# First stage of a four-layer transformer kernel: zeroing first, root behind the scores, distances by ScalarE, loads split, orders new

### What does this kernel compute?

```python
N = layernorm
x = x + window_attention(ctx, N(x), lens, pt, W_a, W_c)            # the stage that is changed
x = x + layer_norm(N(x) + experts8(N(x)), gamma, beta)             # top 2 of 8 experts, gelu
x = x + heads_attention(N(x), ctx, tau, delta, ...)                # three times in all, 16 heads
x = x + experts16_and_shared(N(x), ...)
x = x + heads_attention(...); x = x + experts8(N(x), ...)
x = x + heads_attention(...); x = x + experts8(N(x), ...)

def window_attention(enc, q, src_len, p_t, W_a, W_c):              # q is N(x), 128 x 128 a sequence
    start, end = max(p_t - 16, 0), min(p_t + 16, src_len)
    mask = (idx < start) | (idx > end)                             # idx: the 120 keys
    score = where(mask, -1e9, q @ W_a @ enc.T)
    align = softmax(score) * exp(-(idx - p_t) ** 2 / 128)
    return tanh(concat([align @ enc, q]) @ W_c.T)
```

### Which lines change?

- `zero_values` (the zeroing of `vaug` by GpSimd) comes first among GpSimd's ordered steps, where it stood behind the roots, distances and `turn_rows`.
- `window_apply` only takes the mean off x and no longer waits for the root. The root scales the scores in `window_shift`, the gauss factors in a new step `window_gauss` of VectorE (variance times root times gauss, since the tanh scales by the root once more), and the tanh by ScalarE's scale.
- GpSimd's `window_gauss` (difference, then product) is gone: ScalarE takes Square and then Exp, for each group.
- The mask is multiplied by 1e30 in an instruction of its own, and `wa` comes out negated, so that the shift is one scalar_tensor_tensor of scores, root and mask.
- `window_keys` is split by group. The load of `first` is split by what needs it (context and identity; places; `waT` on SyncE's queue; `wcT`), each with its own semaphore. `heads0` is issued ahead of `keyrows`, and the first expert layer's weights come in five parts (1, 1, 2, 2, 2 experts) in place of four of two.
- The table of costs and arrivals, the warm rule before the first expert layer and all of `URGENCY` are new, so the order of every engine's steps is new in the later layers too. Their computation is the same.

```diff
-MOE_PARTS = 4
+MOE0_FROM = (0, 1, 2, 4, 6, E8)
...
-    add("pool", "zero_values", cost=2.74, after=[("pool", "window_gauss")], rank=9)
-    turned_rows = add("pool", "turn_rows", cost=0.3, after=[arrive["first"]], rank=5)
-    blocks = add("vector", "key_blocks", cost=0.75, after=[arrive["first"]], rank=3)
+    add("pool", "zero_values", cost=2.74, after=[arrive["start"]], rank=0)
+    turned_rows = add("pool", "turn_rows", cost=0.3, after=[arrive["ctx"]], rank=5)
+    blocks = add("vector", "key_blocks", cost=0.55, after=[arrive["ctx"]], rank=9)
...
             room = begin - max(at, free_from + 0.2)
-            if room > WARM_GAP:
-                out += [("warm", turn)] * (int((room - 0.2) / WARM) if turn >= 0 else int((room - 0.2) / 0.3) if at > 5.0 else int((room + 0.2) / FIRST_WARM))
+            if turn >= 0 and room > WARM_GAP:
+                out += [("warm", turn)] * int((room - 0.2) / WARM)
+            elif turn < 0 and at > 4.0 and room > SHORT_GAP:
+                out += [("warm", turn)] * int((room - 0.05) / 0.25)
+            elif turn < 0 and at < 4.0:
+                out += [("warm", turn)] * int((room + 0.2) / FIRST_WARM)
...
         def _(sp):
             sp.dma_start(x[:, :], t["x"]).then_inc(s["x_in"], 16)
+            load(sp, first, "first", FIRST["waT"].start, FIRST["waT"].stop, "wa_in")
             sp.dma_start(lens_i[:, :], t["lens"]).then_inc(s["lens_in"], 16)
+            load(sp, heads[0], "heads0", HEADS["wk"].start, HEADS_N, "heads_in0")
+            expert = MOE_N // E8
+
+            def experts_in(n):
+                load(sp, moeA, "moe0", MOE0_FROM[n] * expert, MOE0_FROM[n + 1] * expert, f"moe0_in{n}")
+
+            experts_in(0)
             load(sp, keyrows, "keyrows", TAU_AT, KEYROWS_N, "keyrows_in")
             load(sp, keyrows, "keyrows", 0, GK, "keyrows_in")
-            load(sp, heads[0], "heads0", HEADS["wk"].start, HEADS_N, "heads_in0")
-            part = MOE_N // MOE_PARTS
-            load(sp, moeA, "moe0", 0, part, "moe0_in0")
+            experts_in(1)
...
-            def window_gauss():
-
-                pool.wait_ge(s["first_in"], 16 * 2)
-                pool.tensor_tensor(by(gauss[:, :], G), over(first[:, FIRST["iota"]], G), bcast(first[:, FIRST["pt"]], KEYS),
-                                   ALU.subtract).then_inc(s["gauss_distance"], 1)
-                pool.wait_ge(s["gauss_distance"], 1)
-                pool.tensor_tensor(gauss[:, :], gauss[:, :], gauss[:, :], ALU.mult).then_inc(s["gauss_arg"], 1)
-
...
         def _(act):
-            load(act, first, "first", FIRST["ctxT"].start, FIRST_N, "first_in")
-            load(act, first, "first", FIRST["waT"].start, FIRST["waT"].stop, "first_in")
+            load(act, first, "first", FIRST["ctxT"].start, FIRST["ident"].stop, "ctx_in")
+            load(act, first, "first", FIRST["iota"].start, FIRST_N, "places_in")
             load(act, first, "first", FIRST["wcT"].start, FIRST["wcT"].stop, "wc_in")
...
-            def window_gauss():
-                act.wait_ge(s["gauss_arg"], 1)
-                act.activation(gauss[:, :], gauss[:, :], ACT.Exp, scale=-1.0 / DEV_POW).then_inc(s["gauss_ready"], 1)
+            def window_gauss(g):
+                cols = slice(g * KEYS, (g + 1) * KEYS)
+                act.wait_ge(s["places_in"], 16)
+                act.activation(gauss[:, cols], first[:, FIRST["iota"]], ACT.Square, bias=first[:, FIRST["pt"]][:, g:g + 1], scale=-1.0).then_inc(s["gauss_arg"], 1)
+                act.wait_ge(s["gauss_arg"], g + 1)
+                act.activation(gauss[:, cols], gauss[:, cols], ACT.Exp, scale=-1.0 / DEV_POW).then_inc(s["gauss_ready"], 1)
...
                 act.wait_ge(s["mix_ps"], g + 1)
-                act.activation(tok(mixed, g), ps_sum[g], ACT.Tanh).then_inc(s["mixed_ready"], 1)
+                act.wait_ge(s["window_rstd"], g + 1)
+                act.activation(tok(mixed, g), ps_sum[g], ACT.Tanh, scale=rstd["window"][:, g:g + 1]).then_inc(s["mixed_ready"], 1)
...
             def window_apply(g):
-                normalise("window", g, [g], x_of, lambda g: tok(xw, g), "xw_ready")
+
+                dve.wait_ge(s["window_var"], g + 1)
+                dve.tensor_scalar(tok(xw, g), x_of(g), mv["window"][:, g, 0:1], None, ALU.subtract).then_inc(s["xw_ready"], 1)
...
                 link(dve.scalar_tensor_tensor(outside[:, cols], pos, w_hi[:, g:g + 1], outside[:, cols], ALU.is_gt, ALU.max))
+                link(dve.tensor_scalar(outside[:, cols], outside[:, cols], MASKED, None, ALU.mult))
+
+            def window_gauss(g):
+
+                cols = slice(g * KEYS, (g + 1) * KEYS)
+                dve.wait_ge(s["gauss_ready"], g + 1)
+                dve.wait_ge(s["window_rstd"], g + 1)
+                dve.tensor_scalar(gauss[:, cols], gauss[:, cols], mv["window"][:, g, 1:2], rstd["window"][:, g:g + 1], ALU.mult,
+                                  ALU.mult).then_inc(s["gauss_scaled"], 1)
 
             def window_shift(g):
                 cols = slice(g * KEYS, (g + 1) * KEYS)
                 dve.wait_ge(s["window_ps"], g + 1)
-                link(dve.scalar_tensor_tensor(align[:, cols], outside[:, cols], MASKED, ps_win[g][:, 0:KEYS], ALU.mult, ALU.subtract))
+                dve.wait_ge(s["window_rstd"], g + 1)
+                link(dve.scalar_tensor_tensor(align[:, cols], ps_win[g][:, 0:KEYS], rstd["window"][:, g:g + 1], outside[:, cols], ALU.mult, ALU.add))
```

More of the change, by code:

```diff
@@ L83, in steps @@
     arrive = {}
-    for name, at in (("start", 0.9), ("x", 3.3), ("first", 5.3), ("wc", 6.3), ("lens", 5.0), ("keyrows", 7.2), ("heads0", 9.4), ("moe0", 13.2), ("small", 14.3), ("b2", 14.5),
-                     ("moe1", 16.8), ("moe2", 20.0), ("moe3", 23.5), ("wq0", 25.7), ("heads1", 25.9), ("heads2", 28.3), ("gated", 36.3), ("wq1", 36.5), ("wq2", 39.2), ("moeB", 51.0)):
+    for name, at in (("start", 0.9), ("x", 3.5), ("ctx", 4.4), ("wa", 4.4), ("places", 4.6), ("wc", 5.4), ("lens", 4.6), ("heads0", 7.6), ("moe0_0", 9.1), ("keyrows", 9.8), ("moe0_1", 11.2),
+                     ("small", 11.9), ("b2", 12.1), ("moe0_2", 15.2), ("moe0_3", 18.4), ("moe0_4", 21.8), ("wq0", 24.0), ("heads1", 25.9), ("heads2", 28.3), ("gated", 36.3), ("wq1", 36.5),
+                     ("wq2", 39.2), ("moeB", 51.0)):
@@ L86, in steps @@
         arrive[name] = add("dma " + name, "arrive", name, cost=at)
[L89 to L93, removed]
+    tables = add("vector", "window_tables", cost=0.3, after=[arrive["places"], arrive["lens"]], rank=0)
@@ L94, in steps @@
     x_done, tanh, turned = {}, {}, {}
-    wv = add("tensor", "window_values", cost=0.7, after=[arrive["first"], arrive["wc"]], rank=1)
+    wv = add("tensor", "window_values", cost=0.55, after=[arrive["ctx"], arrive["wc"]], rank=1)
     wvc = add("scalar", "window_values", cost=0.34, after=[wv])
+    exps = []
     for g in range(G):
[L98 to L113, removed]
@@ L116, in steps @@
[L116 to L120 removed]
+        r = 0 if g == 0 else 5
+        stats = add("vector", "window_stats", g, cost=0.45, after=[arrive["x"]], rank=r)
@@ new lines, in steps @@
+        root = add("pool", "window_root", g, cost=0.55, after=[stats])
+        wa = add("tensor", "window_keys", g, cost=0.3, after=[arrive["ctx"], arrive["wa"]], rank=r)
+        wac = add("scalar", "window_keys", g, cost=0.2, after=[wa], rank=r)
+        apply_ = add("vector", "window_apply", g, cost=0.27, after=[stats], rank=r)
+        front = add("tensor", "window_front", g, cost=0.15, after=[apply_, arrive["ctx"]], rank=r)
+        fc = add("scalar", "window_front", g, cost=0.18, after=[front], rank=r)
@@ new lines, in steps @@
+        sc = add("tensor", "window_scores", g, cost=0.33, after=[fc, wac], rank=r)
+        mix = add("tensor", "window_mix_x", g, cost=0.25, after=[fc, arrive["wc"]], rank=r + 1)
+        mask = add("vector", "window_mask", g, cost=0.85, after=[tables], rank=r)
+        gauss = add("scalar", "window_gauss", g, cost=0.45, after=[arrive["places"]], rank=r)
+        sg = add("vector", "window_gauss", g, cost=0.26, after=[gauss, root], rank=r)
+        sm = add("vector", "window_shift", g, cost=0.58, after=[sc, mask, root], rank=r)
@@ new lines, in steps @@
+        ex = add("scalar", "window_exp", g, cost=0.45, after=[sm], rank=r)
+        al = add("vector", "window_align", g, cost=0.45, after=[ex, sg], rank=r)
+        at = add("tensor", "window_align", g, cost=0.15, after=[al], rank=r)
+        turned[g] = add("scalar", "window_align", g, cost=0.18, after=[at], rank=r)
+        mx = add("tensor", "window_mix", g, cost=0.23, after=[turned[g], wvc, mix], rank=r)
+        tanh[g] = add("scalar", "window_tanh", g, cost=0.18, after=[mx, root], rank=r)
@@ L134, in keys_and_values @@
     def keys_and_values(w, last, free):
-        last = add("tensor", "keys", w, cost=0.845, after=[k_pair[w], arrive["first"], last], rank=3)
+        last = add("tensor", "keys", w, cost=0.845, after=[k_pair[w], arrive["ctx"], last], rank=3)
```

(60 more changed lines are left out.)

297 lines of the change are left out of this document (141 added, 156 removed).

### What does the profiler show before the change?

One profiled execution on the slowest core, in us unless ns is written; L12 is line 12 of the kernel. 1 busy time (PEld: TensorE's weight loads), 2 busy tenths in 40 slices (PEclk: granted clock), 3 DMA queues, 4 the chain that ended last, 5 costly groups with the idle time before them and its releaser, 6 DMA issues.

```text
span 174.2 us, 4842 instructions; the slowest of 8 cores (171.7 to 174.2 us)
## 1 busy us (share of the span) xinstructions
PE 161.8 (93%) x1850; PEld 150.2 (86%) x1850; DVE 87.6 (50%) x271; ACT 87.6 (50%) x239; POOL 43.4 (25%) x127
## 2 busy tenths in 40 slices
PE   7939999999999889988999999999999899999993
PEld 7838899999986778877789999999998799999992
DVE  3875521463637894877775625426244471541211
ACT  2316966466585238045409474664557419434240
POOL 1962752421005522123018300330001500012000
PEclk9996999999999999999999999999999999999998
DMA  5999999999209980000000000000000000000000
GB/s 137 241 293 350 319 339 331 353 357 331 109 0 354 316 290 13 2 4 0 4 0 0 4 4 0 0 6 0 4 0 6 0 0 4 0 4 15 0 4 15
DMA packets 3366, 18.33 MB, mean 105 GB/s; under 512 B 512, under 2 KB 1680, under 8 KB 2448
## 3 DMA queue, kind: packets, MB, share of 16 engines
q1 hardware_dynamic: 2912, 17.57, 31.6%
q10 hardware_dynamic: 432, 0.45, 0.8%
HBM read 17.89 MB, written 0.13 MB: 103 GB/s over the span
## 4 chain that ended last, share of the span: by engine, by line
PE 78%; DVE 11%; issue 5%; ACT 3%; POOL 1%; DVEq 0%; ACTq 0%; POOLq 0%
PE psH L1204 29%; PE psY L1204 28%; PE psS L1204 17%; DVE m_pad L1084 3%; DVE outside L1028 2%; PE psM L1204 1%; PE psH L1433 1%; DVE rden L1093 1%; DVE gated_h L1177 1%; DVE gated_h L1169 1%; ACT hT L950 1%; ACT probs L899 1%; ACT keys_of L890 1%; PE psS L1281 1%; PE psS L1309 0%
## 5 line engine op out<-in xcount | busy, mean ns | idle before, releaser
L950 ACT ACTIVATE hT<-psH,small 128x128 f32<-128x128 f32 x128 | 36.6, 372 | 22.4 <-PE psH L1204 18.4
L1204 PE MATMUL psY<-moeA,hT 128*128 128x128 f32 x256 | 35.0, 278 | 1.1 <-DVE x L1146 0.6
L1204 PE MATMUL psH<-xnT,moeA 128*128 128x128 f32 x256 | 34.9, 277 | 0.4 <-ACT xnT L844 0.4
L1204 PEld LDWEIGHTS psY<-moeA,hT 128*128 128x128 f32 x256 | 31.2, 191 | 2.0 <-ACT hT L946 0.8
L1204 PEld LDWEIGHTS psH<-xnT,moeA 128*128 128x128 f32 x256 | 31.4, 192 | 0.9 <-ACT xnT L844 0.6
L1146 DVE SCALAR_TENSOR_TENSOR x<-psY,comb,x 128x128 f32<-128x128 f32 x32 | 11.2, 349 | 30.5 <-PE psY L1204 27.4
L741 POOL TENSOR_TENSOR rstd_experts<-mv_experts,half 128x1 f32<-128x1 f32 x8 | 4.5, 561 | 57.7 <-DVE mv_experts L999 57.7
L1204 PE MATMUL psY<-moeB,hT 128*128 128x128 f32 x128 | 18.4, 280 | 0.0
L946 ACT ACTIVATE hT<-psH 128x512 f32<-128x512 f32 x16 | 9.5, 596 | 16.8 <-PE psH L1204 16.8
L1204 PE MATMUL psH<-xnT,moeB 128*128 128x128 f32 x128 | 17.6, 277 | 0.0
L1204 PEld LDWEIGHTS psY<-moeB,hT 128*128 128x128 f32 x128 | 15.9, 192 | 0.8 <-issue 0.2
(11 more groups left out here) (174 smaller groups left out, 238.1 us busy)
## 6 DMA issues: line engine op xcount, KB each, us to landing
moeA<-in_moe SPq DMA_DIRECT2D x4, 1024.0 KB, 12.5
moeB<-in_moe SPq DMA_DIRECT2D x1, 4096.0 KB, 35.6
moeA<-in_moe SPq DMA_DIRECT2D x1, 4096.0 KB, 15.7
gated_w<-in_gated SPq DMA_DIRECT2D x1, 1920.0 KB, 23.9
heads<-in_heads SPq DMA_DIRECT2D x3, 516.0 KB, 17.1
heads<-in_heads SPq DMA_DIRECT2D x3, 256.0 KB, 23.9
first<-in_first ACTq DMA_DIRECT2D x1, 245.0 KB, 3.2
small<-in_small SPq DMA_DIRECT2D x1, 188.5 KB, 9.6
```

The source lines that it names most:

```text
L950: last = act.activation(dst[:, cols], bank[:, cols], ACT.Relu if i == 2 else ACT.Gelu, bias=b1)
L1204: return pe.matmul(o, l, r, start=start, stop=stop)
```

### How fast was the old version?

| | |
|---|---|
| time, median of 3 runs | 176.64 us (175.45 to 196.97) |
| the profiled execution, its own time | 176.12 us |
| span of its slowest core, from first to last instruction | 174.2 us |
| spans of the 8 cores | 171.7 to 174.2 us |
| busy of that core's span: PE, DVE, ACT, POOL | 93%, 50%, 50%, 25% |
| DMA | 18.33 MB, mean 105 GB/s |

### Faster or slower?

Faster: a run takes 0.69% less time than it did.

| | before | after |
|---|---|---|
| median of 20 runs | 176.25 us (174.88 to 199.08) | 174.67 us (173.94 to 175.90) |
| ratio, with its 95% interval | | 0.9931 [0.9907, 0.9955] |
| span of the slowest core, profiled execution | 174.2 us | 172.2 us |
| mean of the eight cores' spans, same execution | 172.6 us | 171.2 us |
| busy: PE, DVE, ACT, POOL | 93%, 50%, 50%, 25% | 94%, 50%, 54%, 24% |

The kernel became 0.7% faster, about 1.2 us, where 3.9 us were forecast. The ratio leaves out a few executions that were disturbed on one die, such as the one of 199.08 us.

The account below looks back on a forecast made before the run. Time was taken as the first stage's length plus nearly fixed TensorE work. Savings 2.1 + 0.6 + 1.0 + 0.5 - 0.3 = 3.9 us, counted from the profiled 176.1 us, gave 172.2 us, range 170.4 to 174.7 us.

Parts of the forecast that it names:

- The zeroing holds VectorE back: First stage, group 1's mask: it ran 2.72 us, as long as GpSimd's zeroing; zeroing at the start saves about 2.1 us.
- Keys and values fall into the waits: Before the experts, begun 1.8 us after their input was ready: keys and values move into the first group's waits, about 1 us.
- The root beside transpose and scores: First stage: normalising waited for the root from 4.46 to 5.07 us; running it beside transpose and scores saves about 0.6 us.
- Loads that land by need: First-stage loads: landing by need, together with the keys split by group, gives perhaps 0.5 us.
- The experts overtake their weights: First expert layer: experts started earlier overtake their weights, one part of the case for about 175 us.
- the way to the other side: Crowded VectorE and ScalarE, late gelu table, overtaken weights: only 2.1 us gained, part lost later; about 175 us, within 2% (0.39).
- The new order of the later layers is neutral: Later layers: their new order of steps was taken as neutral, within 1 us either way.
- The 0.3 us put against the change: VectorE: one more mask multiplication, the gauss scaling and perhaps held first memsets cost together about 0.3 us.

### Why was the prediction wrong?

The main cause of the measured outcome: the whole gain comes from moving GpSimd's zeroing to the start, which frees VectorE and keeps TensorE's clock up, and the rest of the change gives more than half of it back, mainly by loads that land later. With the zeroing alone moved the kernel took 172.69 us (ratio 0.9818 [0.9771, 0.9865]); the whole change took 174.67 us (0.9931 [0.9907, 0.9955]). The 2.0 us between them come from the new loads together with two missing warm multiplications of zeros: with the old loads and 10 in place of 8 warm multiplications, and all else of the change kept, it took 172.59 us.

Point by point, as the prediction put it:

- **The zeroing holds VectorE back, 2.1 us.** Right in mechanism. The second mask fell from 2.72 to 0.27 us when only GpSimd's order was changed. The 2.1 us were those of the slowest core; over the eight cores the mask had taken 1.97 us in the mean, so 1.7 us went. The Trainium skill's page "SBUF — State Buffer", section "SBUF: two separate sides", calls the port pair of VectorE and GpSimd an exclusive lock held for a whole instruction, so that the loser blocks fully; the trace agrees: before, the mask ended 0.07 to 0.08 us behind the end of a zeroing on each of the eight cores (10.64 and 10.56 us on the slowest).
- **Keys and values fall into the waits, 1 us.** This step had the wrong mechanism, and its size came out by luck: it and the zeroing, 3.1 us together, stand against 3.3 us for the move alone (176.03 to 172.69). The prediction took the 1.8 us between the ready expert input and the first expert multiplication for keys and values that TensorE had been kept from doing earlier. They stood at the same place in TensorE's order when the zeroing alone was moved. What had made them late on the slowest core was the clock: behind TensorE's wait for the mask the granted clock stood at 0.50 to 0.60 from 12 to 15 us on five of the eight cores, and the key multiplications took 1.81 us on the slowest core in place of 0.98. From the transpose of the first alignment to the first expert multiplication the three cores at the full clock took 4.14 to 4.15 us before, the same as all eight after the move; the five took 5.08 to 5.34 us. Over 152 core executions of before, the 87 with a lowered mean clock were 1.7 us longer (173.35 against 171.64 us), and the slowest of eight is the time. I read the clock of the page's 40 slices, where this dip is a single 6, and went past it.
- **The root beside transpose and scores, 0.6 us.** The root did leave the path, but it was worth nearly nothing. With the loads and the warming of before, the first expert multiplication came at 13.42 us in the mean, against 13.83 us with the zeroing alone moved, so the whole new order of the first stage brought 0.4 us there. Nothing of it reached the end (172.59 against 172.69 us). In the profiled executions 0.4 us were lost between the first expert multiplication and the second group's first out multiplication (19.0 us in place of 18.7), where three cores waited 0.2 to 0.5 us for expert weights, and 0.3 us behind that (137.9 us in place of 137.6). The cause of these losses beyond the weights was not isolated.
- **Loads that land by need, 0.5 us gained.** This step failed, in its sign. Putting the old loads back into the changed kernel made it 1.2 us faster (173.45 us, ratio 0.9871 [0.9830, 0.9911], which just touches that of the whole change). I took a finer cut of a load to be an earlier landing. But `heads0` and the first expert part were now issued half a microsecond earlier, and `wcT`, 128 KB, landed 6.1 to 6.7 us after its issue on five of the eight cores; TensorE, which executes in order, stood before it on these for 1.0 to 2.0 us. Before, it had landed after 4.0 to 5.8 us, and with the old loads put back it landed after 3.9 to 5.5 us. The Trainium skill's page "DMA: Bandwidth & Descriptors", section "Queues, rings and completion order", says that each DMA engine goes round among the queues that have work for it, packet by packet. By that rule large loads on SyncE's queue take turns from the small one on ScalarE's. The trace fits, with the DMA engines fully busy (a share of 1.05 on core 5 from 7 to 9 us, and `wcT` landing near 8 us), but no run here shows the turns themselves, nor which of the loads in front did it.
- **What the prediction left out: the warming.** The diff changes the rule for warm multiplications, and the plan comes to 8 ahead of the first stage in place of 10. I did not speak of it. With the old loads, two more took the time from 173.45 to 172.59 us; with the zeroing alone moved, two fewer took it from 172.69 to 173.65 us. The intervals overlap in both pairs; that the steps are of one size in two kernels, and that cores which multiply at half the rate beyond 8 us come and go with them, is what I rely on. With the new loads kept, two more brought 0.3 us (174.36 us), inside the intervals.
- **The experts overtake their weights.** It stood there as the way to the other side, with 175 us, and this is where the time came out, but it is a small part of the reason. With no wait for weights beyond the first two experts the kernel took 174.23 us, 0.4 us less.
- **The new order of the later layers is neutral, within 1 us.** Right: with the old order from 29.4 us of the plan on it took 174.59 us. The part from the second group's first out multiplication on was 137.7 us with the old order and 137.9 us with the new.

The sum was thus 3.3 us for the zeroing, of which a good part is the clock, in place of 3.1 for zeroing, keys and values; nearly nothing for the root in place of 0.6; and about minus 2 for loads and warming in place of plus 0.5. The 0.3 us put against the change for VectorE's added work were not measured by themselves.

### What carries over to other kernels?

When a change bundles several ideas, price each against the queue it shares: cutting loads finer and putting some of them earlier can be paid for by a load that now shares its time with them, and an engine that executes in order turns one late small load into a stop of everything. Where the time is that of the slowest of eight cores, look at the spread as well as the mean: here the first expert multiplication of the best variants lies within about 0.5 us over the cores, that of the whole change within 2.7 us. And fillers placed by a plan are work too: they keep the rate up when the plan is right, and stand in the way (1.32 us in front of a ready transpose) when a load is late.

### What did the runs show of the hardware that I had not expected?

- Three zeroings of 120x1024 in a row on GpSimd, 0.95 us each, held a 128x120 tensor_scalar of VectorE over more than one of them. On two cores it was let in only behind the third (2.51 and 2.72 us in place of 0.28), on the other six behind the second (1.34 to 1.91 us). GpSimd's arithmetic costs the same operation less: 0.60 us beside a 128x240 tensor_tensor.
- The granted clock can be written as 1.00 while TensorE works at half the rate. On core 0 with the old loads six multiplications took 1.48 us between 9 and 10.5 us, with a granted clock of 1.00 from 5 to 10 us. At the start of every kernel here the warm records stand 0.21 us apart with 1.00 written, where they stand 0.11 us apart later. The duration of like rows tells it, the clock column does not.
- SyncE's issue of a load can itself take long: on core 0 of the changed kernel at most 0.5 us for each of the first seven, then 1.58 us for the next and 0.72 us for a small one behind it. Over the eight cores that next one took 1.14 to 1.84 us.
